# Token loads in small pieces behind the stores: a fused S4D, gating and convolution kernel on eight cores

## The chip, the cores and the metric

The kernel runs on the eight cores of one Trainium2 chip. Each core computes one of the eight batch rows, and no core waits for another. The metric is the time in microseconds of device time of the slowest core, and the median of several executions is what is compared.

## The reference

The input `x` is a float32 array of shape (8, 64, 161, 400): batch, channel, frequency, token. For every batch row b, with the channels as the sequence axis of the state-space layer, the reference computes

```
u  = x as (token, channel, frequency)
y  = causal_convolution(u over the 64 channels, kernel K[frequency]) + u * Dskip
y  = gelu(y); y = Wout @ y + bout                # 161 -> 322 values
x1 = y[:161] * sigmoid(y[161:]) + x              # residual add
g  = sigmoid(Wg @ layernorm(x1) + bg)            # layernorm over all 64 x 161 values of a token
v  = (Wi @ x1 + bi) * g
out = 3-tap convolution over the frequencies(layernorm(v) * w1 + b1; Wc) + bc
```

Both layer norms run over the channels and frequencies of one token, so tokens are independent of each other.

## The kernel before

**Tiling.** The 400 tokens of a core are worked on in four chunks of 100 tokens (`NCHUNK`, `TK`), counted 0 to 3 here. The 161 frequencies are taken in 81 pairs, and four pairs (eight frequencies) make a group, so there are `NG` = 21 groups; the last holds one frequency. A chunk has three stages. In the **mixing** stage the gelu outputs in tile `z` are transposed and multiplied with `Wout` (L784 to L812), the product is gated (L605, L1200) and added to the tokens of `x` that lie in tile `x1` (`add`, L518, on GpSimd). In the **gating** stage `x1` is transposed (L830), multiplied (L845 to L858), put through the sigmoid (L654) and written back into the same tile as the gated value (L1258). In the **last phase** the value is normed (L689, L1273), transposed by `v_channels` (L894), scaled (L1285), split in a high and a low part (L685, L544), convolved by `conv` (L919), evacuated from PSUM into `oring` with the bias added (L1298) and stored to `out` (`store`, L372).

**The next chunk's work inside this one.** The state-space convolution of chunk j+1 (`s4d`, L770) is threaded through gating and the last phase of chunk j. TensorE does groups 0 to 5 in gating, 6 to 9 before `v_channels(0)`, groups 10 and 11 between `v_channels(1)` and `v_channels(2)`, and one group in each of nine later steps of the last phase. Each `s4d(j, g)` waits for its part of `xring` (`x_in`, L756). That ring has seven slots of one group each, loaded in three units: groups 0 and 1, 2 and 3, and 4 to 6 of a round (`XUNITS`). So group 11 belongs to the third unit of the second round, groups 11 to 13 together, which SyncE issues as `load_x(j + 1, 1, 2)`.

**TensorE's order in the last phase.** A step g is `v_channels(g)`, then, where there is one, `s4d` of the next chunk, then `conv(g - 2)`. `conv(k)` waits for the evacuation of `conv(k - 2)` (L901). VectorE's evacuation L1298 of group q waits until the store of group q - 3 has landed, since `oring` has three slots (L1297).

**SyncE's order.** All loads and stores of the steady state are issued by SyncE, in one written order, and go through one hardware queue (q1). Its loop (L419 to L430) goes over steps 0 to 23. Step 1 issues three loads of `xring`, each behind a wait for `s4d`; step 11 issues a fourth. From step 3 on each step issues one store of 200 KB. The tokens of the next chunk are loaded into `x1` over the frequencies that the last phase has already transposed: `load_tokens` waits on `v_transposed` for the last group of its part. There are four parts (`TOKEN_PARTS`), of 9, 6, 4 and 2 groups, issued at steps 8, 14, 18 and 20, in 100 partitions each. At steps 8, 14, 18 and 20 the token load stands ahead of the store of the same step. The first residual add of a chunk waits until all four have landed (L513).

Of the kernel before, what the change touches and what calls it, by code (L numbers as in the profile page):

```python
# [12 lines left out]
B, C, F, T = 8, 64, 161, 400  # L13
# [3 lines left out]
TK = T // NCHUNK  # L17
# [5 lines left out]
GP = 4  # L23
NG = -(-PAIRS // GP)
# [6 lines left out]
GSLOTS = 3  # L31
OSLOTS = 3
VSLOTS = 4
TOKEN_PARTS = [(0, 9), (9, 15), (15, 19), (19, NG)]
FIRST_LATE = 11
GATE_AT = (6, 9, 12)
FIRST_GATES = 6
# [64 lines left out]
def conv_seq_program(nc, xc, xt, ssm, packed, w_rest, gate_in, bi_rows, out):  # L102
    ctx = ExitStack()
    with ctx:
# [231 lines left out]
        @block.sync  # L336
        def _(sp):

            sp.dma_start(ssm_in, ssm).then_inc(state_params_in, 16)
            sp.dma_start(raw, packed).then_inc(weights_in, 16)  # L340
            sp.dma_start(ident[:, :], packed[:, 0:P]).then_inc(weights_in, 16)
            at, width = PACK_AT["w1c"]
            sp.dma_start(w1c[:, :], packed[:, at:at + width]).then_inc(weights_in, 16)
            sp.dma_start(gate_raw[0:C + 1], gate_in[:, 0:2 * FPAD].rearrange("p (a f) -> p a f", a=2)).then_inc(weights_in, 16)
            sp.dma_start(bg_raw[0:C + 1], gate_in[:, 2 * FPAD:]).then_inc(weights_in, 16)
            sp.dma_start(rest_raw[0:KR], w_rest).then_inc(weights_in, 16)
            sp.dma_start(bi_raw[0:32], bi_rows).then_inc(weights_in, 16)

            def load_x(j, r, u):

                slot, n = XUNITS[u]
                g = r * XSLOTS + slot
                n_pairs = sum(pairs_of(g + i) for i in range(n))
                if j == 1 and r == 0:
                    sp.wait_ge(s4d_done, g + n)
                elif j:
                    sp.wait_ge(s4d_done, NG * j + g + n - XSLOTS)
                dst = xring[:, slot:slot + n, :, :].rearrange("p s m t -> p (s m) t")[:, 0:n_pairs, :]
                sp.dma_start(dst, xc[j, :, GP * g:GP * g + n_pairs, :]).then_inc(x_in[u], 16)

            def load_tokens(j, part):

                g0, g1 = TOKEN_PARTS[part]
                f0, f1 = 2 * GP * g0, min(F, 2 * GP * g1)
                sp.wait_ge(v_transposed, NG * (j - 1) + g1)
                sp.dma_start(x1[0:TK, f0:f1, :], xt[j, :, f0:f1, :]).then_inc(tokens_in, 16)

            def store(j, g):

                n = pairs_of(g)  # L370
                sp.wait_ge(out_evacuated, NG * j + g + 1 + PRESET)
                sp.dma_start(out[j, :, GP * g:GP * g + n, :], oring[:, g % OSLOTS, 0:n, :])\  # L372
                  .then_inc(out_stored[g % OSLOTS], 16)

            for u in range(len(XUNITS)):
                load_x(0, 0, u)
            for name, to in (("WgT", 0), ("w0c", C)):
                at, width = PACK_AT[name]
                sp.dma_start(g_src[:, to:to + width], packed[:, at:at + width]).then_inc(gate_source_in, 16)
            for r in range(1, XROUNDS):  # L380
                q0 = r * XSLOTS * GP
                n_pairs = min(XSLOTS * GP, PAIRS - q0)
                sp.dma_start(x_first[r][:, 0:n_pairs, :], xc[0, :, q0:q0 + n_pairs, :]).then_inc(first_x_in[r], 16)
            sp.dma_start(x1[0:TK, F_EARLY:F, :], xt[0, :, F_EARLY:F, :]).then_inc(tokens_in, 16)


            def toeplitz(part):
                q0, q1 = TOEP_PARTS[part]
                sp.wait_ge(lags_stored[q0 // KPAIRS], 16)
                if part == 0:  # L390
                    sp.wait_ge(blocks_cleared, 1)
                for h in range(2):
                    n = min(q1, PAIRS - h) - q0
                    sp.dma_start(toep[64 * h:64 * h + 64, q0:q0 + n, 64 * h:64 * h + 64],
                                 bass.AP(kdram.tensor, (2 * q0 + h) * LAGS, [[1, C], [2 * LAGS, n], [1, C]]))\
                      .then_inc(toeplitz_in[part], 16)

            for k in range(NKCH):
                hs = slice(KCH * k, min(HN, KCH * (k + 1)))
                sp.wait_ge(lags_ready, k + 1)  # L400
                sp.dma_start(kdram.rearrange("(h q) l -> q h l", q=HQ)[:, hs, :], kpad[0:HQ, hs, :]).then_inc(lags_stored[k], 16)
                if k == KFIRST:
                    toeplitz(0)
                    toeplitz(1)
            for part in range(2, len(TOEP_PARTS)):
                toeplitz(part)

            sp.wait_ge(setup_done, 2)
            sp.wait_ge(gate_rows_stored, 32)
            sp.dma_start(x1[0:TK, 0:F_EARLY, :], xt[0, :, 0:F_EARLY, :]).then_inc(first_tokens_in, 16)  # L410

            for j in range(NCHUNK):
                more = j + 1 < NCHUNK
                if more:
                    for u in range(len(XUNITS)):
                        load_x(j + 1, 0, u)
                    for u in range(len(XUNITS) - 1):
                        load_x(j + 1, 1, u)
                for step in range(NG + 3):  # L419
                    if more and step == 1:  # L420
                        load_x(j + 1, 1, len(XUNITS) - 1)
                    for u, (slot, n) in enumerate(XUNITS):
                        before = XSLOTS + slot + n - 1
                        if more and step == (before - LEAD if before >= EARLY else 1):
                            load_x(j + 1, 2, u)
                    for part, (g0, g1) in enumerate(TOKEN_PARTS):
                        if more and step == g1 - 1:
                            load_tokens(j + 1, part)
                    if step >= 3:
                        store(j, step - 3)  # L430

            for s in range(OSLOTS):
                sp.wait_ge(out_stored[s], stored(NCHUNK, 0))

        @block.gpsimd
        def _(pool):
# [66 lines left out]
            def chunk(j, tail):  # L503
                def low(i):

                    pool.wait_ge(rest_highs_ready, NLG * j + i + 1)
                    pool.tensor_tensor(zr[0:TK, (i + 1) % 2, :, HR:2 * HR], z[0:TK, LG * i:LG * i + LG, H0:F],
                                       zr[0:TK, (i + 1) % 2, :, 0:HR], ALU.subtract).then_inc(rest_lows_ready, 1)

                def add(s):  # L510

                    if s == 0:
                        pool.wait_ge(tokens_in, 16 * (len(TOKEN_PARTS) * j + 1))  # L513
                        if j == 0:
                            pool.wait_ge(first_tokens_in, 16)
                    pool.wait_ge(glu_ready, NSUB * j + s + 1)
                    dst = x1[0:TK, 0:F, 2 * s:2 * s + 2]
                    pool.tensor_tensor(dst, dst, glu[s % 2][0:TK].rearrange("p c f -> p f c"),  # L518
                                       ALU.add).then_inc(residual_added, 1)

                low(0)
                low(1)
                for i in range(NLG):
                    if i + 2 < NLG:
                        low(i + 2)
                    add(2 * i)
                    add(2 * i + 1)
                    if j == 0 and 0 <= i - FIRST_GATES < 2 * GSLOTS:
                        pool.wait_ge(residual_added, 2 * i + 2)
                        gate_low(0, (i - FIRST_GATES) // 2, [(i - FIRST_GATES) % 2])  # L530


                for at in (0, LN1):
                    if at:
                        for g in range(GSLOTS, NG):
                            gate_low(j, g)
                    pool.wait_ge(norm_step_done, LN * j + at + 2)
                    pool.tensor_tensor(std[0:TK, :], var_n[0:TK, :], half[0:TK, :], ALU.pow).then_inc(root_ready, 1)


                for g in range(NG):
                    n = pairs_of(g)
                    pool.wait_ge(v_high_ready, NG * j + g + 1)
                    pool.tensor_tensor(vl[:, g % VSLOTS, 0:n, :], vw[:, g % 2, 0:n, :],  # L544
                                       vh[:, g % VSLOTS, 0:n, :].bitcast(F32), ALU.subtract).then_inc(v_low_ready, 1)
                    if not tail and g in GATE_AT:
                        gate_low(j + 1, GATE_AT.index(g))
# [839 lines left out]
```

## Time and profile before

| | |
|---|---|
| Time, median of 3 runs | 747.32 us (746.64 to 794.23) |
| Profiled execution: span of its slowest core | 743.5 us |
| Spans of the eight cores in that execution | 739.2 to 743.5 us |
| TensorE busy | 627.3 us (84%) |
| VectorE busy | 476.4 us (64%) |
| ScalarE busy | 438.5 us (59%) |
| GpSimd busy | 430.7 us (58%) |
| DMA traffic | 54.91 MB, mean 74 GB/s |

The span is the time from the first to the last instruction of a core; the page gives no other time of that execution. The median of the runs is 3.8 us above the span. In the profile a line such as L1298 is a line of the kernel, "idle before" is the time that an engine stood still ahead of such an instruction, and the name behind the arrow is what ended that wait. The last phases of the four chunks lie at about 200 to 258, 369 to 427, 536 to 594 and 703 to 743 us. The fourth one has no next chunk, so it has neither loads nor `s4d` work beside it.

### The profile page before, as it was taken

Reading aid. Unit: us, or ns where it says so; the run is one execution under the profiler, and the core shown is the slowest. Engines: PE = TensorE matmul, PEld = TensorE weight load, DVE = VectorE, ACT = ScalarE, POOL = GpSimd, SP = SyncE. Lnnn points to the kernel's source line nnn. Section 1 sums busy time; section 2 is a strip of 40 time slices with the busy share of each in tenths; the row PEclk is TensorE's granted clock in tenths of the full one; section 3 lists DMA queues with packets and bytes.
Section 4 is the critical chain, followed back from the end, with each engine's and each line's share of the span. In section 5 each row is a group of like instructions: output and inputs, shape, how many; then the busy total and the mean of one; then the engine's idle time right before and its main releaser. Section 6 shows DMA issues by size and latency. Waiting matters only on the chain.

```text
span 743.5 us, 13541 instructions; the slowest of 8 cores (739.2 to 743.5 us)
## 1 busy us (share of the span) xinstructions
PE 627.3 (84%) x4744; PEld 599.4 (81%) x4744; DVE 476.4 (64%) x1010; ACT 438.5 (59%) x972; POOL 430.7 (58%) x484
## 2 busy tenths in 40 slices
PE   1068698999896699999896799999896799799698
PEld 1028598899886699999886799999886799799697
DVE  6992266668763357768773367768773367768766
ACT  2025566678763366678763466678763466368543
POOL 9421289656373279746372379746373389646355
PEclk9999999999998999999998999999998999899889
DMA  8629600100254520000154620000154600000023
GB/s 208 174 44 165 170 1 1 45 1 2 78 150 145 181 75 1 24 23 1 56 159 137 195 82 2 23 23 2 57 160 134 200 2 1 2 1 1 1 88 136
DMA packets 30532, 54.91 MB, mean 74 GB/s; under 512 B 13820, under 2 KB 24726, under 8 KB 29110
## 3 DMA queue, kind: packets, MB, share of 16 engines
q1 hardware_dynamic: 30130, 53.54, 25.1%
q0 software_dynamic: 336, 0.51, 0.4%
q8 instruction: 38, 0.62, 0.4%
q14 instruction: 28, 0.23, 0.1%
HBM read 37.11 MB, written 16.93 MB: 73 GB/s over the span
## 4 chain that ended last, share of the span: by engine, by line
PE 60%; DMA 15%; DVE 12%; POOL 5%; issue 3%; SPq 2%; ACT 2%; DVEq 0%; POOLq 0%
DMA out_dram<-turn 12%; PE ps L919 8%; PE ps L845 6%; PE ps L846 5%; PE ps L847 5%; PE ps L807 4%; PE ps L812 4%; PE ps L808 4%; PE ps L809 4%; PE ps L830 4%; POOL x L518 4%; PE ps L770 3%; DMA x<-in_xt_dram 3%; PE ps L793 3%; PE ps L894 2%
## 5 line engine op out<-in xcount | busy, mean ns | idle before, releaser
L518 POOL TENSOR_TENSOR x<-x,turn 100x322 f32<-100x322 f32 x128 | 159.0, 1264 | 28.7 <-DVE turn L1200 20.2
L498 POOL TENSOR_TENSOR gates<-G,gates 64x256 fp32r<-64x256 f32 x168 | 119.8, 713 | 84.5 <-ACT gates L596 77.7
L544 POOL TENSOR_TENSOR parts<-turn,parts 128x400 fp32r<-128x400 f32 (+1 forms) x84 | 85.9, 1025 | 102.5 <-ACT parts L685 101.7
L1200 DVE TENSOR_TENSOR turn<-ps,turn 100x322 f32<-100x322 f32 x128 | 63.1, 494 | 71.8 <-ACT turn L605 65.9
L919 PE MATMUL ps<-parts,Wself_h 128*128 128x400 f32 x168 | 67.9, 404 | 38.8 <-DVE turn L1298 37.8
L685 ACT ACTIVATE parts<-turn 128x400 fp32r<-128x400 f32 (+1 forms) x84 | 44.1, 525 | 92.8 <-DVE turn L1285 92.4
L845 PE MATMUL ps<-gates,parts 128*100 128x256 f32 x324 | 96.2, 297 | 2.9 <-DVE parts L1218 1.6
L605 ACT ACTIVATE turn<-ps 100x322 f32<-100x322 f32 x128 | 56.2, 440 | 70.9 <-PE ps L812 70.5
L846 PE MATMUL ps<-gates,parts 128*100 128x256 f32 x324 | 91.8, 283 | 0.0
L847 PE MATMUL ps<-gates,parts 128*100 128x256 f32 x324 | 91.6, 283 | 0.0
L807 PE MATMUL ps<-Wh,parts 128*100 128x322 f32 x256 | 85.2, 333 | 1.1 <-DVE turn L1200 0.9
L1285 DVE TENSOR_TENSOR turn<-ps,w1c 128x400 f32<-128x400 f32 (+1 forms) x84 | 46.9, 558 | 55.3 <-PE ps L894 54.0
L812 PE MATMUL ps<-Wr,parts 101*100 101x322 f32 x256 | 81.2, 317 | 0.0
L808 PE MATMUL ps<-Wl,parts 128*100 128x322 f32 x256 | 81.1, 317 | 0.0
L809 PE MATMUL ps<-Wh,parts 128*100 128x322 f32 x256 | 80.8, 316 | 0.0
L1298 DVE TENSOR_TENSOR turn<-ps,obias 128x400 f32<-128x400 f32 (+1 forms) x84 | 46.1, 552 | 48.5 <-DMA out_dram<-turn 46.6
L770 PE MATMUL ps<-toep,xring 128*100 128x128 f32 x542 | 70.7, 283 | 6.6 <-DVE x L1258 3.4
L919 PEld LDWEIGHTS ps<-parts,Wself_h 128*128 128x128 f32 x168 | 34.4, 205 | 45.1 <-issue 39.6
L770 PEld LDWEIGHTS ps<-toep,xring 128*100 128x100 f32 x542 | 64.8, 175 | 7.3 <-issue 3.7
L596 ACT ACTIVATE gates<-G 64x256 fp32r<-64x256 f32 x168 | 67.3, 401 | 2.1
L1258 DVE TENSOR_TENSOR x<-ps,turn 100x512 f32<-100x512 f32 (+1 forms) x84 | 56.2, 669 | 17.0 <-ACT turn L654 7.5
L1182 DVE BATCH_NORM_STATS2 stats<-x 100x6 f32<-100x322 f32 x128 | 62.0, 487 | 2.4 <-POOL x L518 2.4
(144 smaller groups left out, 1616.6 us busy)
## 6 DMA issues: line engine op xcount, KB each, us to landing
out_dram<-turn SPq DMA_DIRECT2D x80, 200.0 KB, 2.4
xring<-in_xc_dram SPq DMA_DIRECT2D x20, 400.0 KB, 3.7
x<-in_xt_dram SPq DMA_DIRECT2D x3, 1800.0 KB
xring<-in_xc_dram SPq DMA_DIRECT2D x7, 600.0 KB, 5.6
x<-in_xt_dram SPq DMA_DIRECT2D x3, 1200.0 KB
x<-in_xt_dram SPq DMA_DIRECT2D x3, 800.0 KB
x<-in_xt_dram SPq DMA_DIRECT2D x1, 2200.0 KB
x<-in_xt_dram SPq DMA_DIRECT2D x1, 1825.0 KB
```

The lines of the kernel that those rows point to most:

```text
L498: pool.tensor_tensor(gates[r, GL + at:GL + at + n, r], G[r, GP * g:GP * g + n, :], gates[r, GH + at:GH + at + n, r].bitcast(F32), ALU.subt ...
L518: pool.tensor_tensor(dst, dst, glu[s % 2][0:TK].rearrange("p c f -> p f c"), ALU.add).then_inc(residual_added, 1)
L544: pool.tensor_tensor(vl[:, g % VSLOTS, 0:n, :], vw[:, g % 2, 0:n, :], vh[:, g % VSLOTS, 0:n, :].bitcast(F32), ALU.subtract).then_inc(v_low ...
L770: ins = pe.matmul(ps[0:TK, conv_bank(j, g), P * i:P * i + P], x, toep[:, GP * g + i, :], start=True, stop=True)
L807: pe.matmul(o, zh[:, k, l, :], Wh[:, :], start=True, stop=False)
L808: pe.matmul(o, zh[:, k, l, :], Wl[:, :], start=False, stop=False)
L809: pe.matmul(o, zl[:, k, l, :], Wh[:, :], start=False, stop=False)
L812: ins = pe.matmul(o, zrT[0:KR, k, l, :], Wr[:, :], start=False, stop=True)
L845: pe.matmul(o, x1h[:, k % 2, i, :], high, start=(i % 2 == 0), stop=False, skip_group_check=True)
L846: pe.matmul(o, x1h[:, k % 2, i, :], low, start=False, stop=False, skip_group_check=True)
L847: ins = pe.matmul(o, x1l[:, k % 2, i, :], high, start=False, stop=False, skip_group_check=True)
L919: ins = pe.matmul(cols, w[:, :], v.rearrange("p n t -> p (n t)"), start=(m == 0), stop=(m == len(work) - 1), skip_group_check=True)
```

## The change

The token loads of the next chunk are cut by group: 21 pieces instead of 4, each of them issued as two DMAs, one for partitions 0 to 95 and one for partitions 96 to 99. Piece g waits for the transpose of group g alone. Pieces are issued at steps 0 to 20, each at the end of its step, behind that step's store where there is one. The threshold of the first residual add counts the 42 DMAs of a chunk.

```diff
-TOKEN_PARTS = [(0, 9), (9, 15), (15, 19), (19, NG)]
+TOKEN_PARTS = NG
+TOKEN_ROWS = (0, 96, TK)
...
-            def load_tokens(j, part):
-
-                g0, g1 = TOKEN_PARTS[part]
-                f0, f1 = 2 * GP * g0, min(F, 2 * GP * g1)
-                sp.wait_ge(v_transposed, NG * (j - 1) + g1)
-                sp.dma_start(x1[0:TK, f0:f1, :], xt[j, :, f0:f1, :]).then_inc(tokens_in, 16)
+            def load_tokens(j, g):
+
+                f0, f1 = 2 * GP * g, min(F, 2 * GP * (g + 1))
+                sp.wait_ge(v_transposed, NG * (j - 1) + g + 1)
+                for r0, r1 in zip(TOKEN_ROWS, TOKEN_ROWS[1:]):
+                    sp.dma_start(x1[r0:r1, f0:f1, :], xt[j, r0:r1, f0:f1, :]).then_inc(tokens_in, 16)
...
                         if more and step == (before - LEAD if before >= EARLY else 1):
                             load_x(j + 1, 2, u)
-                    for part, (g0, g1) in enumerate(TOKEN_PARTS):
-                        if more and step == g1 - 1:
-                            load_tokens(j + 1, part)
                     if step >= 3:
                         store(j, step - 3)
+                    if more and step < NG:
+                        load_tokens(j + 1, step)
...
-                        pool.wait_ge(tokens_in, 16 * (len(TOKEN_PARTS) * j + 1))
+                        pool.wait_ge(tokens_in, 16 * (2 * TOKEN_PARTS * j + 1))
```

## Rows read from the trace of the kernel before

**Rows 1.** The page: its head, and the chain that ended last, by line.
```profile
span 743.5 us, 13541 instructions; the slowest of 8 cores (739.2 to 743.5 us)
...
DMA out_dram<-turn 12%; PE ps L919 8%; PE ps L845 6%; PE ps L846 5%; PE ps L847 5%; PE ps L807 4%; PE ps L812 4%; PE ps L808 4%; PE ps L809 4%; PE ps L830 4%; POOL x L518 4%; PE ps L770 3%; DMA x<-in_xt_dram 3%; PE ps L793 3%; PE ps L894 2%
```

**Rows 2.** Waits of the whole span: engine, line, releaser, total us, times, longest us.
```profile
DVE turn L1298 <- DMA out_dram<-turn: 46.6, 11, 8.9
```

**Rows 3.** Waits of TensorE in the last phases of chunks 0, 1 and 2.
```profile
PE ps L919 <- DVE turn L1298: 14.3, 5, 7.0
...
PE ps L919 <- DVE turn L1298: 11.9, 5, 6.3
...
PE ps L919 <- DVE turn L1298: 10.9, 5, 5.6
```

**Rows 4.** SyncE in order of time: start us, us, line, transfer, count.
```profile
196.62 2.08 SPq L359 DMA_DIRECT2D xring<-in_xc_dram  x2
...
212.75 0.40 SPq L366 DMA_DIRECT2D x<-in_xt_dram  x1
...
215.09 0.33 SPq L372 DMA_DIRECT2D out_dram<-turn  x1
```

**Rows 5.** The chain of waits in order of time, 203 to 265 us: start, us, what.
```profile
215.09 13.70 DMA out_dram<-turn
```

**Rows 6.** Windows: us, busy us by engine, TensorE's granted clock, DMA share, GB/s.
```profile
217.00:219.00 2.00, 2.00 (x18) 2.00 (x18) 1.70 (x3) 1.93 (x5) 1.80 (x4) 1.00 0.78 238
225.00:229.00 4.00, 0.00 (x0) 0.00 (x0) 0.12 (x1) 0.00 (x0) 0.00 (x0) 0.66 0.58 206
244.90:247.90 3.00, 0.02 (x1) 0.01 (x1) 0.70 (x2) 0.00 (x0) 0.00 (x0) 1.00 0.28 92
257.10:263.80 6.70, 6.70 (x33) 6.70 (x33) 1.91 (x4) 3.16 (x9) 0.52 (x2) 0.50 0.79 258
412.00:417.00 5.00, 2.85 (x23) 2.63 (x22) 1.64 (x4) 1.91 (x4) 1.06 (x1) 1.00 0.43 139
417.40:420.80 3.40, 3.40 (x14) 3.38 (x14) 1.06 (x2) 1.20 (x3) 1.50 (x2) 0.50 0.72 225
427.60:431.00 3.40, 3.35 (x14) 3.10 (x14) 0.93 (x2) 2.18 (x8) 0.47 (x1) 0.50 0.55 153
```

**Rows 7.** Line 1298 in each last phase: count, ns, first and last start.
```profile
L1298 DVE TENSOR_TENSOR turn<-ps,obias x21: 262/565/575, 205.0 to 257.8; 128x400 f32<-128x400 f32 x20, 128x100 f32<-128x100 f32 x1
...
L1298 DVE TENSOR_TENSOR turn<-ps,obias x21: 263/565/575, 374.0 to 426.5; 128x400 f32<-128x400 f32 x20, 128x100 f32<-128x100 f32 x1
...
L1298 DVE TENSOR_TENSOR turn<-ps,obias x21: 263/565/575, 541.6 to 593.4; 128x400 f32<-128x400 f32 x20, 128x100 f32<-128x100 f32 x1
...
L1298 DVE TENSOR_TENSOR turn<-ps,obias x21: 264/566/575, 709.7 to 740.9; 128x400 f32<-128x400 f32 x20, 128x100 f32<-128x100 f32 x1
```

**Rows 8.** TensorE in order of time; the last two rows open two successive steps.
```profile
199.96 0.88 PE L894 MATMUL ps<-ident,x 100*128 100x100 f32 x8 [0.75 <-DVE x L1273]
200.68 1.91 PE L770 MATMUL ps<-toep,xring 128*100 128x128 f32 x16
...
238.37 0.43 PE L919 MATMUL ps<-parts,Wself_h 128*128 128x400 f32 x1
...
240.69 0.43 PE L919 MATMUL ps<-parts,Wself_h 128*128 128x400 f32 x1
```

**Rows 9.** DMA issues, whole span: count, KB each, median us to landing.
```profile
out_dram<-turn SPq DMA_DIRECT2D x80, 200.0 KB, 2.4
xring<-in_xc_dram SPq DMA_DIRECT2D x20, 400.0 KB, 3.7
...
xring<-in_xc_dram SPq DMA_DIRECT2D x7, 600.0 KB, 5.6
```

**Rows 10.** Line 359, single loads issued at 196.6 and 533.2 us: time to landing.
```profile
DMA to landing us min/median/max: 3.6/3.6/3.6
...
DMA to landing us min/median/max: 4.7/4.7/4.7
```

## The prediction

> **What bounds the kernel now.** I read the page first: the span, 743.5 us, and the chain that ended last, where 12% stands at a store to `out_dram` [rows 1]. A store is the kernel's output, so the question is who waits for it. The waits answer that: VectorE's evacuation L1298 waited 46.6 us for stores to leave `oring`, in only 11 waits, the longest 8.9 us [rows 2]. Eleven long waits against 84 stores say that a few stores are very late, not that stores are slow. In the three last phases that have a next chunk, TensorE stood 14.3, 11.9 and 10.9 us behind L1298, together 37.1 us [rows 3]. SyncE's order then shows the cause in chunk 0: the token load of nine groups is issued at 212.75 us and the store of group 5 at 215.09 us behind it [rows 4], and that store needs 13.70 us to land [rows 5], against a median of 2.4 us for stores of that size [rows 9]. Between 225 and 229 us TensorE does nothing at all while the queue moves 206 GB/s [rows 6]. So a store queued behind 1800 KB of tokens stops VectorE at the third evacuation after it, and TensorE two convolutions later.
>
> **What an unstopped last phase would take.** From the first L1298 to the last the phases take 52.8, 52.5 and 51.8 us, together 157.1 us; that of the last chunk, without loads and without `s4d`, takes 31.2 us for 20 steps, 1.56 us a step [rows 7]. A step with `s4d` beside it takes 240.69 − 238.37 = 2.32 us [rows 8]. Nine steps have it and eleven have not: 9 × 2.32 + 11 × 1.56 = 38.0 us, say 38.4 us since one or two of the nine convolve at a slot border with more matmuls. Three phases: 115.2 us. If the stops go away whole, the phases give back 157.1 − 115.2 = **41.9 us**. By the other way of counting, the 37.1 us of waits [rows 3] plus the matmuls run at half clock after the stops, it is of the same size.
>
> **The clock behind the phase.** After the stops the granted clock is 0.50, that is 1.2 GHz instead of 2.4: 6.7 us of TensorE's work at the start of the next mixing stage of chunk 1 and 3.4 us at that of chunk 2 lie in such stretches [rows 6]. At full clock half of it goes: 3.3 + 1.7 = **5.0 us**, all of it ahead of work that waits for it. Bounds: 0 to 5.0.
>
> **Does the finer interleaving hold up?** Per step the queue now gets 192 KB, 8 KB and a 200 KB store: 400 KB in 1.56 us is 256 GB/s, and 172 GB/s in a step of 2.32 us. The queue has moved 238 GB/s at a DMA share of 0.78 and 258 at 0.79 [rows 6]; at a share of 1 that would be some 305 to 327. So the first ten steps use some 80% of it, and the queue holds. The time of one load in front of a store: 200 KB at 206 to 305 GB/s is 0.7 to 1.0 us, or 1.9 us if the difference between the landings of 400 and 600 KB (3.7 and 5.6 us) is taken as its price [rows 9]. A slot of `oring` comes round every three steps, 4.7 us: 0.57 for L1298, 0.33 for the issue, up to 0.8 for two token issues ahead, 2.4 to land and 0.8 of queue are 4.9 us, a little over in the worst order, though two issues seldom both fall in front. I take 0.7 us left per phase, bounds 0 and 3: **2.1 us** in all.
>
> The page *DMA: Bandwidth & Descriptors* of the Trainium skill, in "Why a DMA increments its semaphore by 16 and not by 1", says that such a transfer runs on the largest number of engines up to 16 that divides its partitions, so 10 for 100 partitions, 16 for 96 and 4 for 4. The share of 0.58 in the window where almost only the 100-partition load runs [rows 6] agrees with 10 of 16; no run here has 96 partitions yet. With that rule the load would take 0.6 us rather than 1.0, and the 2.1 us above would be nearer to 1.
>
> **SyncE's issues.** An issue costs 0.33 to 0.40 us [rows 4]. 42 instead of 4 in a phase are 38 × 0.33 = 12.5 us of SyncE, which is otherwise waiting; three issues and their waits, about 1.1 us, fit in a step of 1.56 us. `store(q)` stands at step q + 3 behind the wait for the transpose of group q + 2, which TensorE does before `conv(q)`, so that wait never holds a store. Priced at nothing; without that cover it would be part of the 0 to 3 us above. GpSimd's wait for the tokens: the last piece is issued at step 20 and has 25 KB of the group's single frequency; the mixing stage's first add comes several us later, so nothing.
>
> **What is queued behind a wait that is new.** `load_tokens` of group 0 now stands at step 0, ahead of step 1's `load_x(j + 1, 1, 2)`, and waits for `v_channels(0)`. Before, that load was issued at 196.62 us [rows 4], as soon as `s4d` group 6 was done, and it carries the x of groups 11 to 13. TensorE needs group 11 as the second half of the L770 work that starts at 200.68 us, that is at 201.7 us [rows 8]. It landed 3.6 us after its issue, 4.7 us in chunk 2 [rows 10], so by about 200.2: just in time. Now: `v_channels(0)` is the first half of the L894 work from 199.96 us, done at 200.4 [rows 8]; two token issues bring SyncE to 201.1 to 201.2; landing 3.6 to 4.7 us later, with up to 0.7 us of tokens ahead, gives 204.7 to 206.5. TensorE stops for 3.0 to 4.8 us in front of group 11, and `v_channels(2)` and `conv(0)` stand behind it in its order. I take 3.7 us (nearest to the two short landings), three times: **−11.1 us**. The other loads of step 1 are needed ten steps later; that of step 11, five steps: nothing.
>
> **The clock after that stop.** A stop of 3.0 us left the clock at 1.00 (244.9 to 247.9), but in chunk 1, where TensorE was busy for 2.85 of 5 us, it stood at 0.50 for 3.4 us right behind [rows 6]. So each new stop may cost 0 to 3.4 us; I take 1.5, three times: **−4.5 us**.
>
> **Sum.** 41.9 + 5.0 − 2.1 − 11.1 − 4.5 = 29.2 us. Against the profiled span: 743.5 − 29.2 = 714.3 us. The median of the runs is 747.3, 3.8 us above it, so **718 us**. With the kind ends (nothing left in the queue, no lost clock, 3.0 us stops) the gain is 41.9 + 5.0 − 9.0 = 37.9: 709, or 706 if the waits' own count is some us better. With the harsh ones it is 41.9 + 0 − 9 − 14.4 − 4.5 = 14.0: 733. This case's own range is 706 to 731.
>
> **Rivals.**
> *The new stop doesn't come* (the x load lands early enough, or is not in the way as I read it). Against it stands the written order; for it, that landing times of a load alone might be shorter. Gain 41.9 + 5.0 − 2.1 = 44.8: 702 to 703.
> *The queue becomes the bound.* If a token piece takes 1.9 us and a store 0.6, a step costs 2.5 us whatever TensorE does, a phase 50 us: 157.1 − 150 = 7.1, plus 5.0, minus 11.1: 742.5 + 3.8, **746 us**, no change. For it: the 600 KB landings [rows 9]. Against: 238 GB/s while stores run beside the big load [rows 6].
> *Slower: the queue holds each small load until it has landed.* Place: q1, between SyncE's issue and the next transfer. Three transfers a step at about 1.9 us each are 5.7 us a step, 114 us a phase: 157.1 − 342 + 5 − 11.1 = −191, some 938 us. It decides from the point where the sum is −15 us: phases of 166 us in all, 2.8 us a step. Against it: stores of the last chunk follow each other every 1.56 us on average [rows 7] while 200 KB needs over 2 us to land [rows 9], so landings overlap.
> The same page's "Rules for kernel authors" wants 1 MiB per DMA and says that transfers under 64 KB are mostly overhead; with its fixed 2.0 us each taken as occupying the queue, the change would end on this side. The trace's overlapping landings speak against reading it so.
> *The change doesn't spread as meant:* if 96 partitions also ran on 10 engines, a step's queue time would be 1.0 + 0.6 = 1.6 us, about TensorE's 1.56; this costs 1 to 3 us a phase and stays inside my range.
>
> **Chances.** My forecast 0.77, no new stop 0.08, queue-bound 0.10, slower 0.05. 2% of 747.3 is 15 us, about what a measurement tells from no change: faster means below 732.4, slower above 762.3. Faster: 0.75 of the first, 0.08 of the second and a little of the third: 0.83. Same: 0.11. Slower: 0.06. The range that leaves out 2 in 10 reaches from just under the second case to just past the harsh end of the first: 701 to 733.
>
> **What would show it.** Right: L1298's waits for `out_dram` fall from 46.6 us to a few; from first to last L1298 39 to 41 us in each phase; no landing of a store above 5 us; TensorE waits at L770 for `xring<-in_xc_dram`, three times 3 to 5 us, a wait that the trace of before doesn't have; the granted clock is 1.00 through the phases but perhaps low right after that wait. Wrong: phases near 50 us with a DMA share near 1 (queue-bound); no wait at L770 (my reading of step 1); the last add stage waiting for tokens; or clock losses larger than the waits.

## The result

The changed kernel takes **723.2 us** (median of four runs, 722.1 to 726.1) against 747.3 us for the kernel before in the same comparison. In some executions of some of these kernels the cores of one or both dies show a lower granted clock and the time is some per cent longer; medians and ratios here leave those out. The ratio is 0.968, with a 95% interval of 0.965 to 0.970: faster by 3.2%. Its profiled execution took 722.1 us and has a span of 720.0 us on the slowest core, against 743.5 us before [rows 1].

The head of the page after, the chain that ended last by line, and the group of L770. The page is of a core with 719.8 us; the answers below are of the one with 720.0 us.

```profile
span 719.8 us, 13655 instructions; the slowest of 8 cores (712.8 to 720.0 us)
...
PE ps L919 11%; PE ps L845 6%; PE ps L770 5%; PE ps L846 5%; PE ps L847 5%; POOL x L518 5%; PE ps L807 4%; PE ps L812 4%; PE ps L808 4%; PE ps L809 4%; PE ps L830 4%; PE ps L894 4%; DMA x<-in_xt_dram 3%; PE ps L793 3%; PE ps L856 2%
...
L770 PE MATMUL ps<-toep,xring 128*100 128x128 f32 x542 | 71.5, 283 | 22.2 <-DMA xring<-in_xc_dram 15.0
```

The store to `out_dram`, first with 12% before [rows 1], is no longer among the lines that the page lists; what is left of it on the chain are the landings of one store at the end of each of the three phases, 3.2, 4.3 and 3.1 us. In its place L770, the state-space convolution, stands idle for 22.2 us, and 15.0 us of that is a DMA of x.

The waits after (engine, line, releaser: total us, times, longest us), to be read against [rows 2, 3]:

```profile
PE ps L770 <- DMA xring<-in_xc_dram: 15.3, 3, 6.2
...
DVE turn L1298 <- DMA out_dram<-turn: 6.1, 5, 2.5
...
PE ps L919 <- DVE turn L1298: 4.5, 9, 1.0
```

L1298's waits for stores fell from 46.6 to 6.1 us, and the longest from 8.9 to 2.5. A store needs 5.6 us at most to land, 2.6 in the median. What is new is the first row: exactly three waits, one for each chunk that has a next one.

The three last phases, by the first and last start of L1298 (against [rows 7]):

```profile
L1298 DVE TENSOR_TENSOR turn<-ps,obias x21: 261/565/575, 213.4 to 252.0; 128x400 f32<-128x400 f32 x20, 128x100 f32<-128x100 f32 x1
...
L1298 DVE TENSOR_TENSOR turn<-ps,obias x21: 261/564/575, 371.7 to 411.3; 128x400 f32<-128x400 f32 x20, 128x100 f32<-128x100 f32 x1
...
L1298 DVE TENSOR_TENSOR turn<-ps,obias x21: 261/564/575, 530.8 to 569.4; 128x400 f32<-128x400 f32 x20, 128x100 f32<-128x100 f32 x1
```

They last 38.6, 39.6 and 38.6 us, together 116.8 us against 157.1 before. But the first one starts at 213.4 us, where it started at 205.0.

Why it starts late is seen in the order of time. First SyncE (start us, us, line, transfer, count), then TensorE:

```profile
200.36 0.71 SPq L367 DMA_DIRECT2D x<-in_xt_dram  x2
201.11 2.24 SPq L360 DMA_DIRECT2D xring<-in_xc_dram  x3
```

```profile
199.79 0.88 PE L894 MATMUL ps<-ident,x 100*128 100x100 f32 x8 [0.75 <-DVE x L1273]
200.51 1.04 PE L770 MATMUL ps<-toep,xring 128*100 128x128 f32 x8
207.75 2.03 PE L770 MATMUL ps<-toep,xring 128*100 128x128 f32 x8 [6.20 <-DMA xring<-in_xc_dram]
```

The x of groups 11 to 13 was issued at 196.62 us before [rows 4]; now it is issued at 201.11 us, behind the first two token DMAs, and TensorE, done with group 10 at 201.5, waits 6.20 us for it (4.97 and 4.11 us in the other two chunks). Eight matmuls of L770, which took 1.04 us ahead of the wait, take 2.03 us behind it. The windows show why (us, busy us by engine, granted clock, DMA share, GB/s):

```profile
203.00:205.00 2.00, 0.00 (x0) 0.00 (x0) 0.00 (x0) 0.32 (x1) 0.73 (x1) 1.00 0.37 82
205.00:207.70 2.70, 0.00 (x0) 0.00 (x0) 0.00 (x0) 0.00 (x0) 0.00 (x0) 0.78 0.98 298
207.70:213.20 5.50, 5.45 (x24) 5.42 (x25) 1.28 (x3) 0.54 (x1) 1.04 (x1) 0.50 0.47 159
230.00:244.00 14.00, 14.00 (x113) 13.79 (x111) 7.47 (x15) 9.21 (x18) 7.63 (x9) 1.00 0.71 216
```

After the stop the granted clock is 0.50, 1.2 GHz, for 5.5 us (3.3 us at 0.52 and 5.2 us at 0.50 in the other two chunks). From 230 to 244 us TensorE is busy without a gap while the queue moves 216 GB/s: the bytes that stopped it before now pass beside it.

### The profile page after: what moved, and what is told of

Read it like the earlier page. It is cut to its first block, busy times and chain, and to the rows that moved or that the text cites. A ratio compares the mean times of both kernels' runs of the same rounds, so it can differ in the third digit from the quotient of the medians.

```text
span 719.8 us, 13655 instructions; the slowest of 8 cores (712.8 to 720.0 us)
## 1 busy us (share of the span) xinstructions
PE 617.8 (86%) x4744; PEld 591.0 (82%) x4744; DVE 475.3 (66%) x1010; ACT 438.1 (61%) x972; POOL 430.1 (60%) x484
## 4 chain that ended last, share of the span: by engine, by line
PE 66%; DVE 12%; DMA 8%; POOL 6%; issue 3%; SPq 3%; ACT 2%; DVEq 0%; POOLq 0%
PE ps L919 11%; PE ps L845 6%; PE ps L770 5%; PE ps L846 5%; PE ps L847 5%; POOL x L518 5%; PE ps L807 4%; PE ps L812 4%; PE ps L808 4%; PE ps L809 4%; PE ps L830 4%; PE ps L894 4%; DMA x<-in_xt_dram 3%; PE ps L793 3%; PE ps L856 2%
## 5 line engine op out<-in xcount | busy, mean ns | idle before, releaser
L518 POOL TENSOR_TENSOR x<-x,turn 100x322 f32<-100x322 f32 x128 | 159.1, 1265 | 28.1 <-DVE turn L1200 18.5
L770 PE MATMUL ps<-toep,xring 128*100 128x128 f32 x542 | 71.5, 283 | 22.2 <-DMA xring<-in_xc_dram 15.0
L807 PE MATMUL ps<-Wh,parts 128*100 128x322 f32 x256 | 83.9, 328 | 3.1 <-DVE parts L1190 2.3
L770 PEld LDWEIGHTS ps<-toep,xring 128*100 128x100 f32 x542 | 64.7, 174 | 23.6 <-DMA xring<-in_xc_dram 15.6
L809 PE MATMUL ps<-Wh,parts 128*100 128x322 f32 x256 | 79.9, 312 | 0.0
L919 PE MATMUL ps<-parts,Wself_h 128*128 128x400 f32 x168 | 66.1, 393 | 6.0 <-DVE turn L1298 5.1
L646 ACT ACTIVATE parts<-ps 128x400 fp32r<-128x400 f32 (+1 forms) x84 | 41.0, 494 | 38.2 <-PE ps L830 38.1
L654 ACT ACTIVATE turn<-ps,rstd 100x512 f32<-100x512 f32 (+1 forms) x84 | 56.0, 671 | 10.2 <-PE ps L858 8.3
```

The costliest lines, as they stand in the source:

```text
L770: ins = pe.matmul(ps[0:TK, conv_bank(j, g), P * i:P * i + P], x, toep[:, GP * g + i, :], start=True, stop=True)
L807: pe.matmul(o, zh[:, k, l, :], Wh[:, :], start=True, stop=False)
L809: pe.matmul(o, zl[:, k, l, :], Wh[:, :], start=False, stop=False)
L919: ins = pe.matmul(cols, w[:, :], v.rearrange("p n t -> p (n t)"), start=(m == 0), stop=(m == len(work) - 1), skip_group_check=True)
```

## The experiments

The first four were timed in one series and the last four in another, each time beside the kernel before; the ratios are to it, and runs of different series are best compared by them. A time is always that of the slowest core.

**Put the x load back in front.** `e1_x_first`:

```diff
-                    if more and step == 1:
+                    if more and step == 0:
                         load_x(j + 1, 1, len(XUNITS) - 1)
```

> The changed kernel, with load_x(j + 1, 1, 2), the x of groups 11 to 13, issued at step 0 ahead of the first token piece instead of at step 1 behind it. Theory A (the three stops of TensorE in front of s4d group 11 come from the x load queued behind the wait for v_channels(0) and the token issues): the waits of L770 for xring (15.3 us in three) go to under 2 us and so does the half clock behind them (5.75 us of matmuls in a stretch at 0.51 in chunk 0, some 8 us for three). 723 - 15 - 8 = 700 us, range 697 to 706. Rival B (the early x load only meets the token pieces later in the queue, so the same bytes hold up the first stores): L1298 waits for stores instead, time 712 to 722 us.

Measured: **701.9 us**, ratio 0.940 (0.937 to 0.943), 21.3 us faster than the changed kernel. The wait of L770 for `xring` is gone from the waits. TensorE now goes through the place without a stop, and at full speed:

```profile
200.48 1.91 PE L770 MATMUL ps<-toep,xring 128*100 128x128 f32 x16
```

The phases take 38.8, 39.5 and 39.1 us, so the stores did not suffer much; L1298 waits 8.6 us for them in seven waits. Theory A holds and rival B is out. This version beats both kernels.

**The position alone, without the token pieces.** `e2_before_x_behind` is the kernel before and one wait:

```diff
                     if more and step == 1:
+                        sp.wait_ge(v_transposed, NG * j + 1)
                         load_x(j + 1, 1, len(XUNITS) - 1)
```

> The kernel before, with one added wait: SyncE waits for the transpose of group 0 (v_channels(0)) ahead of load_x(j + 1, 1, 2) at step 1; token loads stay in four parts and no DMA is put ahead of the x load. Theory A (the position of the x load alone makes the stop): L770 waits three times about 3 us for xring, half clock behind it, and the time goes up by 3 x 3 us plus 3 x 2 to 3 us of clock: 748 + 9 to 18 = 757 to 766 us. Rival B (the stop needs the token transfers ahead of it in the queue): waits under 1 us each, 748 to 751 us.

Measured: **759.3 us**, ratio 1.016 (1.013 to 1.019). Its waits (its lines are one higher, so L771 is L770 and L1299 is L1298):

```profile
DVE turn L1299 <- DMA out_dram<-turn: 45.4, 12, 8.0
...
PE ps L771 <- DMA xring<-in_xc_dram: 11.7, 3, 4.4
```

The three stops come from the wait in front of the x load, with no token DMA ahead of it. They sum to 8.0 to 11.7 us on the eight cores (8.9 in the middle), where the changed kernel shows 12.2 to 15.3 (12.8 in the middle). So the wait by itself makes about two thirds of the stops, and the two token DMAs ahead, their issues and their bytes, the rest. The stops behind the large token loads are all still there beside them. Theory A.

**One DMA of 100 partitions per piece.** `e3_x_first_one_dma` is `e1_x_first` with

```diff
-TOKEN_ROWS = (0, 96, TK)
+TOKEN_ROWS = (0, TK)
```

> As e1_x_first, but each token piece is one DMA of 100 partitions instead of two of 96 and 4. Theory A (the interleaving is what frees the stores; the partition split only shortens one piece from about 1.0 to 0.6 us of queue, while saving one issue): same as e1_x_first within 4 us, 700 to 706 us, DMA share during the phase lower for the same bytes moved per us of use of 10 engines. Rival B (the 96 + 4 split carries the gain): L1298 waits for stores come back to 5 us or more a phase, 712 to 725 us.

Measured: 705.2 us, ratio 0.944 (0.941 to 0.948), some 0.4% behind `e1_x_first`, with intervals that overlap a little. L1298 waits 8.0 us for stores. That is theory A: once the pieces are small the split hardly matters.

**The split alone.** `e4_four_parts_96` is the kernel before, each of its four loads as two DMAs:

```diff
+                for r0, r1 in zip(TOKEN_ROWS, TOKEN_ROWS[1:]):
+                    sp.dma_start(x1[r0:r1, f0:f1, :], xt[j, r0:r1, f0:f1, :]).then_inc(tokens_in, 16)
```

> The kernel before with its four large token loads in their old places, but each as two DMAs of 96 and 4 partitions. Theory A (a transfer of 100 partitions uses 10 of the DMA engines and one of 96 uses 16): the 1800 KB load takes 7 to 9 us instead of 13, L1298's waits for stores fall from 46.6 to about 20 us and the time to 720 to 730 us. Rival B (the memory or the path limits the load, not the number of engines): waits stay above 40 us, 744 to 750 us.

Measured: **732.0 us**, ratio 0.980 (0.978 to 0.983): a third of the way to `e1_x_first`, and a little slower than theory A's 720 to 730. Its waits for stores fell to 34.3 us only, where the theory had about 20. Its waits (L1300 is L1298), and a window in which the 96-partition load runs:

```profile
DVE turn L1300 <- DMA out_dram<-turn: 34.3, 9, 7.1
```

```profile
224.00:227.00 3.00, 0.00 (x0) 0.00 (x0) 0.00 (x0) 0.00 (x0) 0.00 (x0) 1.00 0.93 303
```

The share is 0.93 at 303 GB/s, where the 100-partition load had 0.58 at 206 GB/s [rows 6]. The store behind the first load takes 11.06 us to land instead of 13.70 [rows 5]. So rival B is out. The shares of 0.58 and 0.93 bear out what the page *DMA: Bandwidth & Descriptors* of the Trainium skill says in "Why a DMA increments its semaphore by 16 and not by 1", 10 engines for 100 partitions and 16 for 96.

**No token loads at all.** `e5_no_tokens` leaves out the token loads of chunks 1 to 3, which then add onto old tokens. It is `e1_x_first` with

```diff
-                    if more and step < NG:
-                        load_tokens(j + 1, step)
```

> e1_x_first without any token load for the chunks 1 to 3 (12.4 MB are left out, so those chunks add onto old tokens). It shows what is left of the token loads' price once they are interleaved. Theory A (a phase of 39.2 us with tokens is TensorE's own time plus 8.6 us of waits in three phases): L1298's waits for stores go to under 1 us, phases from first to last L1298 about 38 us, 692 to 698 us. Rival B (the token loads also slow other work, by the queue or by memory, in ways that the waits don't show): below 690 us. Rival C (the stores wait for x loads and not for tokens): waits stay, 700 us.

Measured: 700.0 us, ratio 0.936 (0.934 to 0.938); `e1_x_first` has 0.940, and the intervals overlap a little. So all that is left of the token loads' price is 0.4%, about 3 us. The phases take 37.1, 38.9 and 37.1 us, 113.1 against 117.4 with tokens. L1298's waits for stores are nearly gone as theory A had it: 2.2 us in two waits. The longer one, 1.9 us, is for a store issued at 391.84 us that needs 4.1 us to land, with no load issued in the 19 us before it; why it is slow is open. But theory A's time of 692 to 698 was too low: the 8.6 us that VectorE waits in `e1_x_first` hardly reach TensorE, whose own waits for L1298 are 4.7 us there and 4.6 us here.

**The piece ahead of the store.** `e6_tokens_ahead_of_store` is `e1_x_first` with the two calls of a step swapped:

```diff
-                    if step >= 3:
-                        store(j, step - 3)
                     if more and step < NG:
                         load_tokens(j + 1, step)
+                    if step >= 3:
+                        store(j, step - 3)
```

> e1_x_first with the token piece of a step ahead of the step's store, as the large parts stood before. Theory A (a piece of 200 KB costs under 1 us of queue, and the wait on v_channels(step) is met about when the store is ready): L1298's waits grow by one piece and two issues in the steps without s4d, 8.6 to 12 to 20 us, 703 to 710 us. Rival B (being behind the store is what matters, the size not so much): TensorE stops in every step, above 715 us. Rival C (the order inside a step is worth nothing): 700 to 703 us.

Measured: 702.2 us, ratio 0.940 (0.937 to 0.943), the same ratio as `e1_x_first`; L1298 waits 5.6 us for stores. Rival C: for pieces of 200 KB, standing behind the store is worth nothing. The likely reason, argued and not shown, is that each store has the piece of the step before ahead of it anyway. What the position is worth for the large parts no run tells.

**More DMAs for the same bytes.** `e7_four_dmas`:

```diff
-TOKEN_ROWS = (0, 96, TK)
+TOKEN_ROWS = (0, 32, 64, 96, TK)
```

> e1_x_first with each token piece in four DMAs (32, 32, 32 and 4 partitions) instead of two; the bytes are the same. SyncE then issues five DMAs a step, some 5 x 0.4 = 2.0 us against steps of 1.56 us without and 2.32 us with s4d. Theory A (SyncE's issue time is the next limit): the eleven steps without s4d grow to about 2.1 us, phases of 43 to 46 us, 714 to 724 us. Rival B (SyncE has room, what counts is bytes): 701 to 704 us.

Measured: **724.6 us**, ratio 0.968 (0.966 to 0.971), some 22 us behind `e1_x_first`. Its waits, the stores of its page, and SyncE in order of time:

```profile
DVE turn L1298 <- DMA out_dram<-turn: 42.9, 32, 3.1
...
out_dram<-turn SPq DMA_DIRECT2D x80, 200.0 KB, 2.4
```

```profile
210.24 0.36 SPq L373 DMA_DIRECT2D out_dram<-turn  x1
210.65 1.76 SPq L367 DMA_DIRECT2D x<-in_xt_dram  x4
212.46 0.36 SPq L373 DMA_DIRECT2D out_dram<-turn  x1
```

SyncE does nothing but issue, one store every 2.2 us, and L1298 waits 32 times for a little while. The wait bears the name of a DMA, but the stores land in 2.4 us, as before [rows 9]; they are issued late. That is theory A, though 0.6 us past its 714 to 724; the phases take 46.0, 45.4 and 43.1 us.

**Fewer, larger pieces.** `e8_three_groups` is `e1_x_first` with seven pieces of 600 KB:

```diff
+TOKEN_EVERY = 3
+TOKEN_PARTS = NG // TOKEN_EVERY
...
+                f0, f1 = 2 * GP * max(0, g - TOKEN_EVERY + 1), min(F, 2 * GP * (g + 1))
...
+                    if more and step < NG and step % TOKEN_EVERY == TOKEN_EVERY - 1:
```

> e1_x_first with seven token pieces of three groups (576 + 24 KB) instead of 21 of one, issued at steps 2, 5, ..., 20 behind the store. Theory A (a store waits for at most one piece; 600 KB cost 1.8 to 2.5 us of queue, a slot of oring comes round every 4.7 us or more): landings up to 5 us, a few us of waits a phase, 702 to 710 us. Rival B (fewer issues win over shorter pieces): 696 to 700 us. Rival C (anything above one group stops the stores as before): above 720 us.

Measured: 703.1 us, ratio 0.940 (0.937 to 0.943), with 9.9 us of waits of VectorE for stores. That is theory A, and as fast as 21 pieces: what has to be avoided is 1800 KB in front of a store, not 600.

## Why the prediction came out as it did

**The bound and its cure.** The mechanism was right, and the sum too: 41.9 us for the phases less 2.1 us left in the queue were forecast as 39.8, and the trace shows 157.1 − 116.8 = 40.3 us. That the sum is so close is in part luck. `e5_no_tokens` puts the phases without any token load at 113.1 us, not 115.2, and 116.8 − 113.1 = 3.7 us were left in the queue, not 2.1; the two misses nearly cancel. Two signs were a little off as well: two phases take 38.6 us where 39 to 41 were named, and the slowest store needed 5.6 us where 5 were. `e4_four_parts_96` shows that a load of fewer microseconds already gives back 2.0%, and `e5_no_tokens` that nothing more than 0.4% is to be had from the tokens.

**The clock behind the phase**, 5.0 us. Borne out for the pair of slowest cores, 2 before and 4 now: the mixing stages behind the first two last phases (252 to 258 and 411.5 to 418 us) run at a granted clock of 1.00, where it was 0.50 before [rows 6]. It is not a gain of every core. Core 4 had 1.00 in these places before already (258 to 264, 427.6 to 431 us); instead its last phases were longer, 161.3 us. Core 7, which now ends with the same 720.0 us, still has 0.72 from 411.5 to 417.5 us.

**The x load behind a new wait.** The mechanism was right, place and count included. The term was too small: 11.1 us forecast, 15.3 us on core 4, 15.0 on core 3 and 12.2 to 13.2 on the other six. The step that failed is the landing time: it was taken as the 3.6 and 4.7 us of the load's old place [rows 10], with up to 0.7 us of tokens ahead, and it was 6.6, 5.4 and 4.5 us in the new one. Of the 6.6 us the issue itself took 1.29, against 0.35 in the other two chunks, and the queue moved only 82 GB/s between 203 and 205 us; what held the two is open. `e2_before_x_behind`, without tokens ahead, has 8.9 us of stops in the middle of its cores against 12.8, so the token pieces ahead account for the smaller part.

**The clock after that stop**, 4.5 us forecast. Stretches of 5.5, 3.3 and 5.2 us at the lower level, half of which is lost: 7.0 us. All three stops lowered the clock, and the forecast had averaged over some that would not. Its bound was inconsistent too: it priced the stretch of 3.4 us [rows 6] at up to 3.4 us a stop, where half of it, 1.7 us, is what its own rule for the term before gives, and its harsh end then kept 4.5 us. The measured prices are 2.8, 1.7 and 2.6 us a stop, because two of the stretches are longer than the one it went by. With the stop, 4.2 us above its term, these 2.5 us are more than the 5 us by which the time lies above the forecast.

Together: 40.3 + 5.0 − 15.3 − 7.0 = 23.0 us, against 743.5 − 720.0 = 23.5 us in the spans. Core 4 compared with itself gives 161.3 − 116.8 − 15.3 − 7.0 = 22.2 us without a clock term behind the phase, against 741.0 − 720.0 = 21.0. And the two terms of the stop, 22.3 us, are what `e1_x_first` gets back: 723.2 − 701.9 = 21.3 us.

**SyncE's issues**, priced at nothing. Nearly right for three DMAs a step, as they are part of the 3 us that `e5_no_tokens` leaves for the token loads, but with little room: in `e1_x_first` two token issues take 0.8 to 0.9 us, and near the end of a phase a store is issued about 0.6 us after its evacuation is done, because SyncE is still at the tokens. Two issues more per step cost 22 us. That GpSimd would not wait for the tokens was right: after the first chunk L518 has no such wait.

**The rivals.** The queue-bound case is out (share 0.71 with TensorE busy without a gap), and so is the one in which the queue holds each load until it has landed: between 216 and 220 us the changed kernel issues three stores 1.3 and 2.1 us apart, each pair with two token DMAs between, and a store takes 2.6 us to land. That 96 partitions might run on 10 engines is answered by `e4_four_parts_96`, with a share of 0.93. The one without a new stop is what `e1_x_first` built: it was put at 702 to 703 us and came to 701.9. "Rules for kernel authors" on the page *DMA: Bandwidth & Descriptors* of the Trainium skill advises to coalesce many small transfers. The runs agree only at one end: 84 DMAs a chunk cost 22 us of SyncE's issues against 42. At the other end the measurement decides otherwise: four large loads (747 and 732 us) are far slower than 7 or 21 pieces (703 and 702 us), since a store waits behind them.

## What to carry to other kernels

In an in-order queue ask of every large transfer which small and urgent one stands behind it; cutting 1800 KB into pieces of 200 to 600 KB, interleaved with the stores, took away nearly all of its price. When such pieces come earlier in the issuing engine's order, each brings its wait along: look at what is queued behind the first one, and issue ahead of it whatever is needed soonest. That one line was worth 21 us of 723 here, almost as much as the whole change.

## What the runs showed of the hardware beyond that

Every stop of TensorE that the x load ended in the changed kernel, three on each of the eight cores and 3.75 to 6.2 us long, was followed, at once or after 1 us, by 3.2 to 6.1 us at a granted clock of 0.50, 1.2 GHz; on core 4 the stops cost about half as much again. In `e2_before_x_behind` the 24 stops are shorter, 2.6 to 4.4 us. After 11 of them the clock stayed at 1.00 for the next 8 us; all 11 lasted under 3 us. After the other 13 it fell, and four of these had lasted under 3 us too (2.64, 2.67, 2.87 and 2.98). So stops of under 3 us went either way here, and the nine of 3.1 us and more all brought the lower level.

An issue on SyncE is not always of the same length: the median of a token issue is 0.358 us in the changed kernel and 0.420 us in `e7_four_dmas`, with single ones of 1.4 to 1.7 us, while before the median was 0.317 us. The token DMAs differ in number, size and partitions, so these runs do not tell which of them makes the difference:

```profile
L367 SPq DMA_DIRECT2D x<-in_xt_dram x126: 254/358/1706, 200.4 to 567.0; - x126
```

```profile
L367 SPq DMA_DIRECT2D x<-in_xt_dram x252: 254/420/1372, 203.6 to 572.4; - x126
```
